# Decoder layer on eight cores: the first q fill in two banks, other orders around the first max tiles, value folds 2 and 3 in the loop, block 1's rows by single words

**Trace summary.** One profiled execution on the slowest core, in us unless ns is written; L12 is line 12 of the kernel. 1 busy time (PEld: TensorE's weight loads), 2 busy tenths in 40 slices (PEclk: granted clock), 3 DMA queues, 4 the chain that ended last, 5 costly groups with the idle time before them and its releaser, 6 DMA issues.

```text
span 163.0 us, 2694 instructions; the slowest of 8 cores (162.2 to 163.0 us)
## 1 busy us (share of the span) xinstructions
PE 155.6 (95%) x954; PEld 138.8 (85%) x954; DVE 116.2 (71%) x218; ACT 95.8 (59%) x146; POOL 47.2 (29%) x71
## 2 busy tenths in 40 slices
PE   8887988989999999999999999999999999999994
PEld 5566677879999999999888888889999999999873
DVE  2556859859966788878886779777995675557463
ACT  3017848755888567665766586666643666875300
POOL 3808671245134499910000000003300094000020
DMA  4899720000000000260000014032000000000000
GB/s 102 208 286 285 209 75 0 4 2 0 0 2 0 4 2 0 33 160 0 4 1 0 0 42 115 2 75 77 4 0 0 0 0 4 0 13 2 0 4 13
DMA packets 8221, 7.05 MB, mean 43 GB/s; under 512 B 3957, under 2 KB 7248, under 8 KB 8208
## 3 DMA queue, kind: packets, MB, share of 16 engines
q1 hardware_dynamic: 8208, 6.88, 16.7%
HBM read 5.35 MB, written 0.11 MB: 33 GB/s over the span
## 4 chain that ended last, share of the span: by engine, by line
PE 83%; DMA 6%; DVE 3%; ACT 3%; issue 1%; SPq 1%; POOLq 0%; POOL 0%
PE banks L1090 31%; PE banks L1127 29%; PE banks L955 9%; DMA wqk<-in_wqk 6%; PE banks L943 3%; PE banks L1027 2%; PE banks L1000 2%; PE banks L988 2%; PE banks L924 1%; ACT pr_hi L649 1%; PE banks L1050 1%; ACT banks L651 1%; PE banks L1036 1%; DVE acc L779 1%; ACT G L617 1%
## 5 line engine op out<-in xcount | busy, mean ns | idle before, releaser
L649 ACT ACTIVATE pr_hi<-banks 128x768 fp32r<-128x768 f32 (+2 forms) x50 | 40.6, 812 | 41.3 <-PE banks L1090 41.3
L725 DVE TENSOR_REDUCE maxes<-banks 128x1 f32<-128x482 f32 x69 | 44.5, 654 | 16.1 <-PE banks L955 15.6
L872 DVE TENSOR_TENSOR pr_lo<-banks,pr_hi 128x768 fp32r<-128x768 f32 (+3 forms) x43 | 38.5, 895 | 6.4 <-ACT banks L651 6.1
L651 ACT ACTIVATE banks<-banks 128x768 f32<-128x768 f32 (+2 forms) x44 | 35.5, 807 | 0.0
L1090 PE MATMUL banks<-q_lo,cT_hi 96*128 96x384 f32 (+1 forms) x96 | 26.8, 360 | 0.4 <-DVE pr_lo L872 0.4
L955 PE MATMUL banks<-cT_hi,q_hi 96*128 96x482 f32 x69 | 26.4, 384 | 0.4 <-ACT q_hi L621 0.4
L1127 PE MATMUL banks<-pr_hi,cN_hi 128*97 128x384 f32 (+1 forms) x96 | 26.7, 345 | 0.0
L1090 PE MATMUL banks<-q_hi,cT_hi 97*128 97x384 f32 (+1 forms) x96 | 25.6, 348 | 0.0
L1090 PE MATMUL banks<-q_hi,cT_lo 96*128 96x384 f32 (+1 forms) x96 | 25.3, 345 | 0.0
L1127 PE MATMUL banks<-pr_hi,cN_lo 128*96 128x384 f32 (+1 forms) x88 | 23.8, 344 | 0.0
L1127 PE MATMUL banks<-pr_lo,cN_hi 128*97 128x384 f32 (+1 forms) x88 | 23.8, 344 | 0.0
(11 more groups left out here) (129 smaller groups left out, 161.8 us busy)
## 6 DMA issues: line engine op xcount, KB each, us to landing
cT_raw<-in_ctxT SPq DMA_DIRECT2D x2, 568.5 KB, 10.8
cN_raw<-in_ctx SPq DMA_DIRECT2D x2, 528.0 KB
wqk<-in_wqk SPq DMA_DIRECT2D x2, 448.0 KB, 8.4
wvo<-in_wvo SPq DMA_DIRECT2D x2, 448.0 KB, 9.9
G_st<-G SPq DMA_DIRECT2D x2, 192.0 KB, 2.7
o_st<-o_sb SPq DMA_DIRECT2D x2, 150.0 KB, 2.7
r_st<-rrow SPq DMA_DIRECT2D x2, 150.0 KB, 3.5
q_hi<-negmax SPq DMA_DIRECT2D x18, 0.5 KB, 2.0
```

The source lines that it names most:

```text
L649: nc.scalar.activation(pr_hi[:, s % RING, part, 0:width], pair[:, part, :], ACT.Exp, scale=float(DH) ** -0.5).then_inc(hi_done, 1)
L651: nc.scalar.activation(full[:, part, :], pair[:, part, :], ACT.Exp, scale=float(DH) ** -0.5).then_inc(exp_done, 1)
L725: nc.vector.tensor_reduce(maxes[n][:, t, p:p + 1], here[:, 0:PW], AX.X, ALU.max).then_inc(misc_free, 1)
L872: low = nc.vector.tensor_tensor(pr_lo[:, r, part, 0:width], full, pr_hi[:, r, part, 0:width].bitcast(F32), ALU.subtract)
```

**Timings so far.**

- time before, median of 3: 165.18 us (164.91 to 182.37)
- profiled execution: time, span: 164.78 us, 163.0 us
- spans of the 8 cores: 162.2 to 163.0 us, granted clock 1.0 on nearly all
- busy: PE, PEld, DVE, ACT, POOL: 95%, 85%, 71%, 59%, 29%

**Computes.**

```python
x = x + attn(layernorm(x), wq, wk, wv)               # causal, rope, 100 queries, d = 128
x = x + xattn(layernorm(x), ctx, Wq, Wk, Wv, Wo, bo)  # 16 heads of 64, 1444 keys of width 96
x = x + ffn(layernorm(x), ternary_weight, bias, act_scale)

def xattn(x, context, Wq, Wk, Wv, Wo, bo):
    q = (x @ Wq).reshape(B, Nq, h, dh)
    k = (context @ Wk).reshape(B, Nk, h, dh)
    v = (context @ Wv).reshape(B, Nk, h, dh)
    scores = einsum('bqhd,bkhd->bhqk', q, k) * scale
    out = einsum('bhqk,bkhd->bqhd', softmax(scores), v).reshape(B, Nq, h * dh)
    return out @ Wo + bo
```

**Modification.** The fill q of heads 0 to 3 of item 0 is done as two fills ("q2", heads 0 and 1, and "q", heads 2 and 3) in two banks, so that tile 0 (queries 0 to 127) of the first max tiles waits for the copy of the first alone. The second q fill moves behind tile 1, and its ScalarE copies behind the copies of the context (high_N). Of the value folds, 0 and 1 stay ahead of tile 2 and 2 and 3 move into step 2 of the loop. The row transposes of tiles 0 and 1 are done before the first scores, in banks 2 and 3 with semaphores of their own; 3 idle matmuls instead of 5 stand before the last one. The full exponentials of step 0 go to r_st in SBUF instead of back into their banks. Rows of block 1 go from negmax to q_hi by three DMAs of single words, as those of the other blocks did, and the transpose "neg" with its copy is gone. PT, AO and T2 of item 1 are one step later, and a GpSimd split, a GpSimd power and one VectorE operation change places.

```diff
-        q_raw = r_st
+        q_raw = o_sb[0]
...
-        RINGED = [MISC + 1, SPARE, MISC]
+        RINGED = [SPARE, MISC + 1, MISC]
...
-                 ("AO", 0, 0), ("T2", 0, 0), ("q", 0, 0), ("q", 0, 1), ("g", 0, 0), ("g", 0, 1),
-                 ("g", 0, 2), ("g", 0, 3), ("row", 0, 0), ("row", 0, 1)]
+                 ("AO", 0, 0), ("T2", 0, 0), ("q2", 0, 0), ("q", 0, 0), ("q", 0, 1), ("g", 0, 0), ("g", 0, 1)]
...
+        ROW_BANKS = [ST + 2, ST + 3]
...
-        for s, what in ((1, "S"), (3, "PT"), (4, "AO"), (7, "T2")):
+        for s, what in ((1, "S"), (4, "PT"), (5, "AO"), (8, "T2")):
             put(0, s, what, 1)
...
-        put(0, 4, "neg", 0, 1)
+        for j in (2, 3):
+            put(0, 2, "g", 0, j)
...
+        def heads(what, n, j):
+
+            if what == "q2":
+                return 0, 2
+            return (2, 4) if (n, j) == (0, 0) else (0, 4)
...
-            if n in POOL_LOW:
+            if n in POOL_LOW or n == 0:
                 eng.wait_ge(exp_done, exps(n))
...
-                if (n, part) == BY_TE:
-                    freed(sp, USE["neg", n, part])
-                else:
-                    sp.wait_ge(neg_done, part if n == 0 else NB + part)
...
+                sp.wait_ge(neg_done, part if n == 0 else NB + part)
+                for tile, column, at in row_moves(n, part):
+                    sp.dma_start(q_hi[n][DC:DC + 1, at:at + P - column].bitcast(F32),
+                                 negmax[n][column:P, tile:tile + 1].bitcast(F32)).then_inc(row_in_s[n], 16)
...
# gpsimd
+            split_q(1)
             split_N(0)
-            split_q(1)
-            for n in POOL_LOW[:2]:
+            for n in POOL_LOW[:3]:
                 low_probs(n)
             power(1, 1)
-            for n in POOL_LOW[2:]:
+            for n in POOL_LOW[3:]:
                 low_probs(n)
...
# scalar
+            high_q(0, 0, "q2")
             high_q(0, 0)
-            take("q", 1)
             for part in range(PARTS):
                 high_N(0, part)
-            for j in range(NG):
-                take("g", j)
-            take("row", 0)
-            take("row", 1)
+            take("q", 1)
+            take("g", 0)
+            take("g", 1)
+            take_rows(0)
+            take_rows(1)
...
                     full = full_probs(width) if n in POOL_LOW else pair
+                    if n == 0:
+                        full = full_probs(width, r_st)
...
# vector
             consume("T2", 0, 0)
-            turned(1, ahead_free, 1)
             dve.wait_ge(ahead_ready, 2)
             nc.vector.tensor_copy(V[1][:, :], banks[0:S, SPARE, AHEAD["V"]]).then_inc(ahead_free, 1)
+            consume("q2", 0, 0)
             consume("q", 0, 0)
...
             for t in range(EARLY):
                 first_max(t)
+            turned(1, ahead_free, 1)
...
# tensor
-                pe.wait_ge(qhi_done, 1)
+                if TILES[0][t] + P <= 2 * S:
+                    pe.wait_ge(qfirst_done, 1)
+                else:
+                    pe.wait_ge(qhi_done, 1)
...
+            def rows(i):
+
+                for t in range(*ROW_TILES[i]):
+                    pe.wait_ge(max0_done, ROW_TILES[i][1])
+                    mm = nc.tensor.transpose(banks[0:DC + 1, ROW_BANKS[i], t * P:(t + 1) * P], neg_cols[:, t, :], ident[:, :])
+                mm.then_inc(row_ready, 1)
...
+            fill("q2", 0, 0)
             fill("q", 0, 0)
-            fill("q", 0, 1)
             first_max(0)
             first_max(1)
+            fill("q", 0, 1)
             fill("g", 0, 0)
             first_max(2)
-            fill("g", 0, 2)
-
+            rows(0)
             scores(0, 0, 0)
             scores(0, 0, 1)
-            fill("row", 0, 0)
-            idle(5, ST + 2)
-            fill("row", 0, 1)
+            freed(pe, USE["g", 0, 0])
+            idle(3, MISC + 1)
+            rows(1)
```

More of the change, by code:

```diff
@@ L120, in decoder_layer @@
         negmax = [sb(f"negmax{n}", [P, NT_MAX], F32R) for n in range(2)]
-        neg_rows = sb("neg_rows", [4, P], F32R)
-        BY_TE = (0, 1)
         sums = sb("sums", [SP, Q // SP])
@@ L185, in decoder_layer @@
         ahead_ready = sem("ahead_ready")
+        row_ready, row_taken = sem("row_ready"), sem("row_taken")
         st_ready, pv_done, misc_ready = sem("st_ready"), sem("pv_done"), sem("misc_ready")
@@ L189, in decoder_layer @@
         hi_done, exp_done, o_evac = sem("hi_done"), sem("exp_done"), sem("o_evac")
+        qfirst_done = sem("qfirst_done")
         qhi_done, cThi_done, cNhi_done = sem("qhi_done"), sem("cThi_done"), sem("cNhi_done")
@@ L254, in decoder_layer @@
         for items in (*AT[0], *AT[1]):
-            items.sort(key=lambda item: (item[0] in LATE, item[0] == "neg"))
+            items.sort(key=lambda item: item[0] in LATE)
         BEFORE = 1
@@ L261, in decoder_layer @@
         USE = {item: use for use, item in enumerate(USES)}
-        INPUT = {"QK": "T1", "V": "T1", "AO": "PT", "q": "T2", "F": "T3"}
+        INPUT = {"QK": "T1", "V": "T1", "AO": "PT", "q2": "T2", "q": "T2", "F": "T3"}
+        def heads(what, n, j):
+            if what == "q2":
+                return 0, 2
+            return (2, 4) if (n, j) == (0, 0) else (0, 4)
         def bank_of(use):
@@ L268, in by_act @@
         def by_act(use):
-            return USES[use][0] in ("g", "row") or USES[use] == ("q", 0, 1)
+            return USES[use][0] == "g" or USES[use] == ("q", 0, 1)
         def freed(eng, use):
@@ L291, in decoder_layer, with full_probs @@
         assert all(n < STEPS and n % BSTEPS for n in POOL_LOW)
-        def full_probs(width):
-            return o_st.rearrange("p a q -> p (a q)")[:, 0:2 * width].rearrange("p (a q) -> p a q", a=2)
+        def full_probs(width, to=None):
+            return (o_st if to is None else to).rearrange("p a q -> p (a q)")[:, 0:2 * width].rearrange("p (a q) -> p a q", a=2)
         def low_ready(eng, n):
@@ L320, in row_moves @@
             whole = [t for t in range(first, end) if t > 0 and TILES[n][t] - TILES[n][t - 1] < P]
-            end -= len(whole)
-            joined = [(0, end - first)] if (n, part) == BY_TE else [(t, 1) for t in range(end - first)]
-            moves = [(t, tiles, 0, TILES[n][first + t]) for t, tiles in joined]
+            moves = [(t, 0, TILES[n][t]) for t in range(first, end - len(whole))]
             for t in whole:
                 at = TILES[n][t - 1] + P
-                moves.append((t - first, 1, at - TILES[n][t], at))
+                moves.append((t, at - TILES[n][t], at))
             return moves
@@ L481, in split_q @@
                 freed(pool, USE["q", 0, j])
-                nc.gpsimd.tensor_tensor(out=q_lo[0][:, j * GROUP:(j + 1) * GROUP], in0=q_raw[0:DC, j - 1, :],
+                nc.gpsimd.tensor_tensor(out=q_lo[0][:, j * GROUP:(j + 1) * GROUP], in0=q_raw[0:DC, j * GROUP:(j + 1) * GROUP],
                                         in1=q_hi[0][0:DC, j * GROUP:(j + 1) * GROUP].bitcast(F32),
@@ L584, in high_N, with high_q @@
                     nc.scalar.activation(last_hi[n][:, :], cN_raw[n][0:ROWS, FULL, :], ACT.Copy).then_inc(cNhi_done, 1)
-            def high_q(n, j):
-                use = USE["q", n, j]
+            def high_q(n, j, what="q"):
+                use = USE[what, n, j]
+                first, end = (h * S for h in heads(what, n, j))
                 act.wait_ge(misc_ready, use + 1)
-                nc.scalar.activation(q_hi[n][0:DC, j * GROUP:(j + 1) * GROUP], banks[0:DC, bank_of(use), 0:GROUP],
-                                     ACT.Copy).then_inc(qhi_done, 1)
+                nc.scalar.activation(q_hi[n][0:DC, j * GROUP + first:j * GROUP + end], banks[0:DC, bank_of(use), first:end],
+                                     ACT.Copy).then_inc(qfirst_done if what == "q2" else qhi_done, 1)
             def evacuate(n, blk):
@@ L614, in take, with take_rows @@
                     nc.scalar.activation(q_hi[0][0:DC, j * GROUP:(j + 1) * GROUP], here[0:DC, 0:GROUP], ACT.Copy).then_inc(qhi_done, 1)
-                    nc.scalar.activation(q_raw[0:DC, j - 1, :], here[0:DC, 0:GROUP], ACT.Copy).then_inc(act_free, 1)
-                elif what == "g":
+                    nc.scalar.activation(q_raw[0:DC, j * GROUP:(j + 1) * GROUP], here[0:DC, 0:GROUP], ACT.Copy).then_inc(act_free, 1)
+                else:
                     nc.scalar.activation(G[0:DC, 4 * j:4 * j + 4, 0:D], here[0:DC, :].rearrange("p (h d) -> p h d", h=4),
                                          ACT.Copy).then_inc(act_free, 1)
-                else:
-                    cols = slice(*(t * P for t in ROW_TILES[j]))
-                    nc.scalar.activation(q_hi[0][DC:DC + 1, cols], here[DC:DC + 1, cols], ACT.Copy).then_inc(act_free, 1)
+            def take_rows(i):
+                act.wait_ge(row_ready, i + 1)
+                cols = slice(*(t * P for t in ROW_TILES[i]))
+                nc.scalar.activation(q_hi[0][DC:DC + 1, cols], banks[DC:DC + 1, ROW_BANKS[i], cols], ACT.Copy).then_inc(row_taken, 1)
```

(23 more changed lines are left out.)

**Forecast.** From the loop's start TensorE was taken to bound the kernel, the front giving nothing. The loop terms, 0.9 - 0.4 - 0.5 - 0.1 - 0.2 = -0.3 us, gave 164.8 us, range 163.7 to 166.3.

**After the run.** Run time went up by 0.72%.

The change made the kernel slower: 166.25 us against 165.08 us, medians of 20 runs each, ratio 1.0072 with the 95% interval [1.0045, 1.0099]. The profiled execution took 165.71 us (before 164.78), its span 163.8 us (before 163.0); the cores lie between 163.2 and 163.8 us at clocks of 0.999 to 1.0. The medians are of all executions, while the ratios leave out those over 1.5% above the fastest of the same kernel, here 2 of before and 1 of after, all over 180 us.

What follows compares the result with a forecast made beforehand.

Steps and rivals of the forecast that it cites:

- The row of block 1 stays hidden: In the loop: the row moves have about 6 us until block 1 needs them, so they cost nothing.
- The folds cost 0.9 us in the loop: Value folds 2 and 3, before hidden behind the reductions, cost TensorE about 0.9 us in the loop.
- What the waits give back: In the loop: removed waits and work, entered in the sum as - 0.4 - 0.5 - 0.1 - 0.2 us.
- the wait for pr_lo: Step 0's full exponentials in SBUF remove this TensorE wait of 0.42 us, entered as 0.4.
- the wait for negmax and its transpose: In the loop, single-word rows remove the 0.54 us wait and the transpose, about 0.1 us.
- The later PT: In the loop: moving PT later should save a wait of 0.2 us.
- The front gives nothing: Before the loop: third reduction ends at 23.0 us instead of 22.44, yet the loop starts at about 23.7 us, as before.
- The other side: Strongest way to a slower kernel: front slips, TensorE's pace upset, ScalarE late; 166.5 us.
- a front that slips: Before the loop, in the slower case: the front slips by the whole 0.6 us of the reductions.
- an upset pace: Slower case: a gap of about 1 us before the folds upsets TensorE's pace.
- a late ScalarE: Slower case: ScalarE is late for step 3 because of the two fold copies.

**Why the prediction was wrong.**

The forecast was 0.3 us faster, as a front that gives nothing and a loop with 0.9 us of added value folds against 1.2 us of waits and work removed. Measured was 0.7% slower (ratio 1.0072 [1.0045, 1.0099], 166.25 against 165.08 us), inside the range of 163.7 to 166.3 but on the other side of no change: the direction was missed.

**The cause.** Two losses together made the kernel slower: the two value folds in step 2 of the loop cost 1.96 us instead of 0.9, and the row of block 1 came late and cost 0.81 us in step 6, where the prediction had put nothing. With one of them undone, the time of the kernel before came back: with the last max fill of block 1 ahead of PT, ratio 1.0001 [0.9991, 1.0012]; with the folds ahead of the loop, ratio 1.0002 [0.9976, 1.0028].

- **The row of block 1 stays hidden: wrong.** This step had the path wrong and not only a size. The prediction said that the single-word moves had about 6 us. They had 2.8: the last maximum is written at 37.03 us, and the last term of step 6's scores, which needs the row, is due at 39.83. Three moves are issued one after the other, about 0.6 us each, and the last lands 2.0 us after its issue, at 40.5. TensorE waits, and step 6 takes 3.37 us instead of 2.56. In the kernel before, 6 us would fit the way from the maximum (35.90 us) to the last term of step 7 (42.35 us); the row is needed in step 6 (39.77 us), after 3.9 us. Of these the change itself took another 1.1: it removed the transpose from step 4's list, PT stands in that list where AO stood, and so the last max fill slipped to the last slot of the step (35.92 instead of 34.59 us). With the order of PT and that max fill swapped and nothing else, step 6 took 2.53 us and the kernel 164.78 us against 164.76 before. With the moves alone put into the kernel before, the max slipped in the same way, and step 6 grew by 1.05 us.
- **The folds cost 0.9 us in the loop: mis-sized, 1.96.** Their work was right (0.93 us of weight loads, PEld). But a fold fill needs two banks of a ring of three at once, and in step 2 VectorE empties them late: it reduces four maxima in a row from 27.13 us on, behind step 0's low parts and the mask of the self-attention scores of item 1. TensorE stood or crept for 1.0 us. With the folds ahead of the loop step 2 took 2.28 us; with them in step 10 it took 2.27, and they cost 1.22 us there.
- **What the waits give back: the right places, too small a sum.** Predicted were 1.2 us, measured 1.75 in the loop. Without the wait for pr_lo the stretch up to step 2 is 0.50 us shorter (0.4 predicted), and without the wait for negmax and its transpose step 4 is 0.87 shorter, 0.14 of it moved to step 5 with AO (0.6 predicted). The later PT saved 0.43 in step 3, 0.2 predicted. No experiment took these three apart.
- **The front gives nothing: right within 0.2 us, in part by luck.** The first folds started at 19.42 us (19.4 predicted) and the third reduction ended at 23.11 us (23.0 predicted). But the prediction's own terms (16.54, then 1.26, about 0.3 and two copies of 0.5 us) add up to 19.1, and one link was wrong: the copies of the second q fill did not wait behind the context copies, which ended at 17.7 us, but for the fill itself, which TensorE does behind tile 1. With this fill between tiles 0 and 1 the front was 0.67 us shorter.
- **The other side** that the prediction named (a front that slips, an upset pace, a late ScalarE) gave nearly the measured time, 166.5 us, for reasons that did not occur: the front did not slip, filling its gap took nothing away (ratio 1.0084), and ScalarE, which stood idle for 0.40 us ahead of step 3's exponential, was not late.

The sum, then: gains of 1.95 us (0.20 in the front, 1.75 in the loop), which just pay for folds of 1.96, and the late row, 0.81 us, as the rest. That is 0.5% of the ratio. The other 0.2% goes with single cores that ran longer at a lower granted clock: 8 executions of the kernel after had one, and in the 11 others the median is 165.72 us, 0.64 above the 165.08 of before (see the last section).

The Trainium skill ("DMA: Bandwidth & Descriptors", Rules for kernel authors) says to issue a DMA early, do other work and wait for it late, so that its fixed setup cost overlaps. The trace agrees: the same three moves cost 0.8 us with 2.80 us from the maximum to the need, and nothing with 3.75.

**What to carry to other kernels.**

Where work is dealt out over slots by the length of a list, taking an item out moves its neighbours: before pricing a removed transpose, find out where the producer of the transfer lands, and count from there issue by issue to the instruction that needs it. A transfer's slack is read between the last producer and the first consumer in the trace, step by step, and not from a step's name. Work that needs several buffers of a ring at once is priced by when the ring's slowest reader gives them back, not by its own length.

**What the runs showed of the hardware.**

Three moves of 128 single words each, issued from one queue, took about 0.6 us of issue each, in series (0.47 to 0.61 us over the 23 such moves of the kernel after), and landed 2.0 us after their issue (1.8 to 2.1); the one move of three rows of the kernel before took 0.83 us of issue.

Single cores at a mean granted clock of 0.98 to 0.99, which took 1.5 to 3.7 us longer than their neighbours, came more often in the kernels whose step 6 waits for the row (0.55 to 0.77 us by the profile): in 17 of 66 executions. By kernel it was 8 of 19 of the kernel after (its execution of 184 us is not counted), 1 of 10 with the folds ahead of the loop, 3 of 10 with them in step 10, 1 of 10 with the q fill between the tiles, 2 of 7 with the gap filled, 2 of 10 with the moves alone. In those without that wait it was 1 of 57 (0 of 10 with the maximum ahead of PT, 1 of 47 of the kernel before). To these come 18 executions of the kernel before that were timed beside the kernel after and have no clocks on record; 2 of them, at 166.47 and 166.65 us, look like such cases.

That the wait is the cause was not shown, only that the two go together. The kernel with the maximum ahead of PT has the same gap ahead of the first folds, and the kernel before has waits of 0.54 and 0.42 us elsewhere in the loop, so a short stop of TensorE is not enough by itself. No execution with such a core was traced, so in which stretch the clock fell stays open. The Trainium skill ("TensorE: Matmul & The Clock Gate", A second HAM failure mode: psum-queue depth-cycling) tells of frequent short idle times between groups of matmuls with which the granted clock went back and forth between its half level and the full one. A mean of 0.99 over 163 us would fit about 3 us at the half level, an estimate from these two numbers; no run here shows it directly.
